# Where VectorE's divisions stand in the step of a blocked halo attention

## The edit

In each odd step from 3 on, the call of window moves from the head of VectorE's step to its end, behind the maxima and the eviction. The last window of a row stays where it is, behind step 12. window gets a wait of its own on win_done, for the windows before it, and a semaphore increment behind that wait.

```diff
             def window(w, number, done, steps):
+                dve.wait_ge(win_done, number + HEAD)
+                dve.sem_inc(passed_dve, 1)
                 dve.wait_ge(pv_done, done)
...
                     for s in range(TILES):
-                        if s % 2 and s >= 3:
-                            w = (s - 3) // 2
-                            window(w, w0 + (WINDOWS * t + w), s0 + (STEPS * t + 2 * s), d0 + (WINDOWS * t + w))
                         for ahead, unit in units(s, False):
                             maxima((t + ahead) % NB, unit, m0 + (24 * t + 24 * ahead + unit))
                         for item in PLANS[t][s]:
                             task(t, item, p0 + at(t, item), at(t, item))
                         for ahead, unit in units(s, True):
                             maxima((t + ahead) % NB, unit, m0 + (24 * t + 24 * ahead + unit))
+                        if s % 2 and s >= 3:
+                            w = (s - 3) // 2
+                            window(w, w0 + (WINDOWS * t + w), s0 + (STEPS * t + 2 * s), d0 + (WINDOWS * t + w))
```

More of the change, by code:

```diff
@@ L204, in build @@
         passed_sp = sem("passed_sp")
+        passed_dve = sem("passed_dve")
         passed_pe = sem("passed_pe")
```

## The program it belongs to

```python
x = x + _L0_conv_ref(_gn(x), ...)        # x: (8, 256, 96, 96) f32, group norm with 32 groups
# inside: 8 heads of 32, blocks of 8x8 queries, windows of 14x14 keys (halo 3)
q = einsum('bchw,oc->bohw', x, q_weight)      # 64 queries in each of 144 blocks of an image
kv = einsum('bchw,oc->bohw', x, kv_weight)    # padded by 3, 196 keys and values for each block
attn = einsum('bnqd,bnkd->bnqk', q, k) * SCALE + pos_embed_rel(q, height_rel, width_rel)
out = einsum('bnqk,bnkd->bnqd', softmax(attn, axis=-1), v)
```

## Where the time went without the edit

| what | us |
|---|---|
| median of 3 runs (5971.72 to 5997.35) | 5992.26 |
| the profiled execution: time / span | 5997.18 / 5995.6 |
| PE (TensorE matmul) busy | 4951.6 (83%) |
| PEld (TensorE weight load) busy | 3498.2 (58%) |
| DVE (VectorE) busy | 3670.1 (61%) |
| ACT (ScalarE) busy | 2236.8 (37%) |
| POOL (GpSimd) busy | 2198.1 (37%) |

### Profiler output for the unedited kernel

One profiled execution on the slowest core, in us unless ns is written; L12 is line 12 of the kernel. 1 busy time (PEld: TensorE's weight loads), 2 busy tenths in 40 slices (PEclk: granted clock), 3 DMA queues, 4 the chain that ended last, 5 costly groups with the idle time before them and its releaser, 6 DMA issues.

```text
span 5995.6 us, 296026 instructions
## 1 busy us (share of the span) xinstructions
PE 4951.6 (83%) x125589; PEld 3498.2 (58%) x125589; DVE 3670.1 (61%) x6377; ACT 2236.8 (37%) x4706; POOL 2198.1 (37%) x2548
## 2 busy tenths in 40 slices
PE   0058888888888888888888898888888888888887
PEld 0036666666666666666666666666666666666665
DVE  5736666566666666666655665666656666566665
ACT  0024433334344443344333343433333434334333
POOL 3123343333433334243343334333342433434343
PEclk9989999999999999999999999999999999999999
DMA  7845455444545445454454545544454544545444
GB/s 253 300 120 151 130 157 153 140 140 136 153 149 152 147 132 162 131 159 145 133 163 127 149 133 153 156 137 148 131 157 135 159 144 135 163 127 158 139 141 145
DMA packets 436687, 905.46 MB, mean 151 GB/s; under 512 B 67738, under 2 KB 277602, under 8 KB 435074
## 3 DMA queue, kind: packets, MB, share of 16 engines
q1 hardware_dynamic: 359458, 653.50, 36.3%
q0 software_dynamic: 75872, 232.37, 12.4%
HBM read 564.44 MB, written 321.20 MB: 148 GB/s over the span
## 4 chain that ended last, share of the span: by engine, by line
PE 57%; DVE 15%; issue 14%; DMA 7%; POOL 3%; ACT 2%; SPq 1%; DVEq 0%; POOLq 0%; ACTq 0%
PE pvb L690 14%; PE stb L672 8%; PE proj L590 7%; DVE rr L978 7%; PE proj L608 7%; PE proj L578 6%; PE mxb L651 6%; PE stb L665 5%; PE proj L560 4%; DVE nm L972 3%; DVE vt L884 3%; DMA qs<-q_mem 2%; DMA k_mem<-knat 2%; ACT qnat L788 1%; DMA bl<-b_mem 1%
## 5 line engine op out<-in xcount | busy, mean ns | idle before, releaser
L828 ACT ACTIVATE prob<-stb 128x512 f32<-128x512 f32 (+1 forms) x2496 | 1276.8, 562 | 1883.6 <-PE stb L672 1883.5
L972 DVE TENSOR_REDUCE nm<-mxb 128x2 f32<-128x448 f32 x2322 | 1350.9, 617 | 527.5 <-PE mxb L651 523.4
L512 POOL TENSOR_TENSOR ostage<-osc,ostage 128x256 f32<-128x256 f32 x576 | 415.9, 730 | 2635.0 <-DVE osc L982 2633.4
L690 PE MATMUL pvb<-prob,vt 128*32 128x64 f32 (+1 forms) x27648 | 1125.6, 247 | 80.2 <-issue 80.1
L690 PE MATMUL pvb<-prob,ones 128*32 128x64 f32 (+1 forms) x27648 | 1106.6, 244 | 78.3 <-issue 78.2
L978 DVE RECIPROCAL rr<-pvb 128x256 f32<-128x256 f32 x576 | 1008.0, 1750 | 139.5 <-PE pvb L690 136.4
L651 PE MATMUL mxb<-ks,qs 128*64 128x256 f16 x9288 | 778.2, 279 | 150.1 <-DVE nm L972 132.4
L690 PEld LDWEIGHTS pvb<-prob,vt 128*32 128x32 f32 x27648 | 714.4, 114 | 315.1 <-issue 312.6
L672 PE MATMUL stb<-qs,ks 128*64 128x128 f16 (+1 forms) x19968 | 806.0, 225 | 78.2 <-issue 78.0
L690 PEld LDWEIGHTS pvb<-prob,ones 128*32 128x32 f32 x27648 | 766.6, 113 | 92.9 <-issue 90.3
L672 PEld LDWEIGHTS stb<-qs,ks 128*64 128x64 f16 x19968 | 600.1, 114 | 368.2 <-issue 345.5
(11 more groups left out here) (68 smaller groups left out, 4030.8 us busy)
## 6 DMA issues: line engine op xcount, KB each, us to landing
ks<-k_mem SPq DMA_DIRECT2D x588, 208.0 KB, 3.5
qs<-q_mem SPq DMA_DIRECT2D x582, 192.0 KB, 5.0
k_mem<-knat SPq DMA_DIRECT2D x196, 416.0 KB, 3.1
ostage<-in_x POOLq DMA_DIRECT2D x392, 192.0 KB, 2.9
q_mem<-qnat SPq DMA_DIRECT2D x196, 384.0 KB, 2.8
b_mem<-qnat SPq DMA_DIRECT2D x194, 384.0 KB, 3.1
out_x<-ostage POOLq DMA_DIRECT2D x384, 192.0 KB, 5.5
qs<-in_x SPq DMA_DIRECT2D x64, 768.0 KB, 6.9
```

Source lines behind the costliest of these rows:

```text
L690: mm = nc.tensor.matmul(o, v, prob[:, g, h].rearrange("p r q -> p (r q)")[:, c0:c0 + n], start=(blk == m and m % 2 == 0 and g == 0 and kin ...
L828: nc.scalar.activation(prob[:, g, :, r0:r0 + n, :], stb[g][:].rearrange("p (h r q) -> p h r q", h=GH, r=2)[:, :, r0:r0 + n, :], ACT.Exp).t ...
L972: nc.vector.tensor_reduce(nm[:, m // 6, 2 * g:2 * g + 2, m % 6], windows, axis=AX.XY, op=ALU.max, negate=True).then_inc(max_done, 1)
```

## On the chip

Faster: a run takes 1.2% less time than it did.

| | before | after |
|---|---|---|
| median, us | 5993.43 (4 runs, 5971.72 to 5997.35) | 5917.73 (4 runs, 5905.69 to 5929.44) |
| ratio to before, 95% interval | | 0.988 (0.9856 to 0.9904) |
| the profiled execution's span, us | 5995.6 | 5917.7 |

A forecast was written before the change was run, and what follows sets the result against it. TensorE, 83% busy, was taken to set the time; -132 + 30 + 20 gave about -80 us, and with a little taken off for gaps of issue 5920 us, 5865 to 5985 in 8 of 10 cases.

The forecast's parts named there:

- the third unit: Steps 7 and 9: TensorE's idle time before mxb's third unit, waiting for the step's first maximum; nearly all of 132 us goes.
- the weighing of step 10: Step 10's weighing waits for the window, which now ends late: 0.2 to 0.4 us, 20 to 38 us over 96 rows.
- the turn of a row: Step 11's window pushes step 12's maxima and eviction, and the last window about 0.2 us into steps 0 and 1: up to 20 us.
- gaps of issue: Gaps in TensorE's issue that the stalls hid: a little taken off the gain of about 80 us, giving 5920 us.
- Steps 4, 6 and 8 have no such wait: No wait for the window there: their odd step has no third unit or they themselves hold a longer task.
- The rival: Late-pushed window holds weighing of steps 8 and 10 by 0.9 us: 173 against 132 saved, near 6035 us; slower by over 0.5%: 0.13.

## Looking back

### Why the prediction was right, and where it was not

**The main cause.** Before, the division of two blocks stood at the head of VectorE's odd steps from 3 on, 2.18 us long. In steps 7 and 9 TensorE computes three units of scores, whose maxima VectorE takes, into two alternating banks, so it needs the first maximum of the same step before it may write the third unit, and it stood idle for it: 132.4 us in the whole run. With only the divisions of steps 7 and 9 moved behind the maxima that wait is 0.5 us and the kernel takes 5912.95 us against 5996.15; with only those of steps 3, 5 and 11 moved it takes 6024.16. With the reciprocal cut to 32 of its 256 columns the two orders take 5810.80 and 5802.71, not to be told apart. So the gain is the wait in steps 7 and 9, and it came from the length of the division ahead of the maxima.

**The time.** 5920 us was predicted and 5917.73 measured. The sum was -132 for the third unit, +30 for the weighing of step 10 and +20 at the turn of a row, with some 10 us more for gaps of issue (idle time of TensorE in which it waits for nothing that the profile shows). By the step lengths of the two profiled executions, steps 7 and 9 gave 113.5 us and step 8 gave 2.7, while step 10 took 14.3, step 6 took 19.5 and steps 1 to 5 together took 6.4: -76.0 in all. The main mechanism was right, but that the time was met to 2 us is partly luck: the sum took 18 us too much for the third unit and nothing for step 6, and too high a cost for the weighing, the turn and the gaps, and these errors cancel.

**The third unit of steps 7 and 9.** Predicted: nearly all of 132 us, in close to two waits in each row of blocks. There were 96 waits in step 9 and 68 in step 7, and they are gone. In step 9 the whole of it was won: 81.2 us over 96 rows. Step 7 gave 32.3 us only. Its wait of 57.0 us went, but its gaps of issue rose from 31.6 to 57.4 us; with only the divisions of 7 and 9 moved they were 36.7, and step 7 gave 60.4. The prediction had such gaps in its sum, but at less than half of this rise. Why they are larger with all five divisions moved is not shown.

**The weighing of step 10.** Predicted 20 to 38 us, measured 14.3. The mechanism is as told: the weight load stands idle 0.52 us in each of 96 rows until the division is done, 2.78 us into the step. But it stood idle 0.37 us there before, so the weighing's matmuls begin only 0.15 us later, 2.84 us into the step in place of 2.69.

**Steps 4, 6 and 8 have no such wait.** No weighing waits in them, but step 6 is held in another way, which the prediction put at nothing. The division of step 5 is done 2.33 us into step 6 (median), so the maxima of step 6 begin at 2.24 and not 1.24, and its third unit waits: 22.2 us in all, and step 6 is 19.5 us longer.

**The turn of a row.** This is the step that was furthest off: "about 0.2 us into steps 0 and 1 ... up to 20 us". Step 12 is 3.04 us long (median). The division of step 11 fills the first 2.36 us of it, the maxima and the eviction of values come behind, and the last division starts 0.89 us later in step 0. Step 1 is some 0.88 us longer in nearly every row, 77.7 us in all. That this did not make the change worth nothing is a second thing that the prediction left out: step 2 got shorter by 92.1 us. The wait for the load of queries fell from 35.7 to 0.4 us; that load is issued 0.68 us earlier, as the keys of step 11 are now evicted ahead of the division. The gaps of issue in step 2 fell from 130.9 to 89.1 us, but they came back in steps 3 to 5: over steps 1 to 5 they are 408.8 us before and 416.0 after, and these steps together are 6.4 us longer. Such gaps end as TensorE's instructions arrive (last section), so a later start may cost nothing where TensorE would have stood waiting for them. Moving only the divisions of 3, 5 and 11 shows both terms (step 1 +79.0, step 2 -90.8) and no gain. How much of this is the earlier load and how much the later start is not shown; no run moved the load alone.

**The rival.** That the weighing of steps 8 and 10 would be held by 0.9 us each, for 6035 us, did not come: step 8 is 2.7 us shorter, step 10 14.3 us longer.

### What to carry to other kernels

On an engine that takes its work in order, a long operation that nobody waits for soon belongs behind the short ones that another engine needs in the same step; look, step by step, for what reads each result, and move only what stands ahead of such a reader. Of the five places moved here, two brought the gain (83 us by themselves) and the other three by themselves cost 28 us: 17.9 of these are in step 6, whose maxima the division of step 5 held up. Moving only the two was no faster, beyond the spread of the runs, than moving all five (5912.95 us against 5917.73). A delay may be free where the delayed engine meets, a little later, something that it would have waited for: add up the steps between two such meetings (here 1 to 5: +6.4 us) and do not read the length of one step (step 1: +77.7).

### What the runs showed of the hardware

A stall of TensorE cost more than its length here. Before, in a step 7 where VectorE's division also waited for GpSimd, TensorE stood idle for 2.72 us and then ran at a lower clock (timeline, start us, us):

```profile
3036.13 0.49 DVE L982 TENSOR_TENSOR osc<-pvb,rr 128x128 f32<-128x128 f32 x2 [2.35 <-POOL ostage L512]
...
3037.20 0.41 PE L651 MATMUL mxb<-ks,qs 128*64 128x256 f16 x4 [2.72 <-DVE nm L972]
...
3039.11 1.07 PE L672 MATMUL stb<-qs,ks 128*64 128x128 f16 x16
...
3045.66 0.64 PE L672 MATMUL stb<-qs,ks 128*64 128x128 f16 x16
```

The same 16 matmuls take 1.07 us and, a step later, 0.64. The stretches (busy us and number of instructions of each engine, then the granted clock, DMA share, GB/s):

```profile
3038.50:3041.00 2.50, 2.50 (x36) 1.57 (x30) 0.60 (x2) 1.09 (x2) 0.00 (x0) 0.52 0.40 157
...
3045.30:3050.00 4.70, 3.94 (x84) 2.70 (x76) 4.67 (x10) 1.72 (x4) 0.73 (x1) 1.00 0.02 5
```

The mean granted clock was 0.52 in the stretch behind the stall and 1.00 later, close to the two levels of 1.2 and 2.4 GHz. The Trainium skill ("TensorE: Matmul & The Clock Gate", Part 1) says that the clock is halved when the engine has been idle and given back when it is busy; this stretch agrees. The clock is not what made the change faster, though the 30.4 us that TensorE is busy less in the profiled execution after may come from it. Steps of 512 columns whose first four matmuls took over 0.5 us, and not 0.41, numbered 91 of 1,053 before and 54 of 1,053 after, but 88 of 1,054 with only the divisions of 7 and 9 moved, where the gain is as large. The mean granted clock of a whole run was 0.957 to 0.964 before and 0.966 to 0.969 after; with only 7 and 9 moved it was the lowest, 0.952 to 0.957, and with only 3, 5 and 11 moved, in the slowest kernel, 0.967 to 0.969. So the time does not follow the clock.

TensorE's gaps of issue end as its instructions arrive. Before and after, the page has a queue of the kind "instruction" (packets, MB, share):

```profile
q8 instruction: 1034, 16.94, 1.2%
```

Each packet is 16 KB. From the first step on, 335 gaps of TensorE, 480.0 us, are put to issue before the change, and 327 of them end 1.2 to 1.7 us after such a packet has landed (median 1.41); of its 208 other waits 29 do. After the change it is 378 of 385, 514.1 us. So these gaps look like waits for TensorE's own instructions. This is read from the traces; no run changed the number of instructions alone.

VectorE's reciprocal was dear: 1.748 us for 256 columns and 0.348 for 32, so 6.25 ns for each further column ((1748 - 348) / 224), where the maxima read 448 columns in 0.6 us.
